# First-layer experts in pairs of tiles: weights stationary and staged per pair, four recurrences between the slots, part 1's rows loaded in two pieces

**Profile.** How to read it: one execution, slowest core, us unless ns; L and a number is a source line. 1 busy time by engine, 2 the same in 40 slices (tenths; PEclk the granted TensorE clock), 3 DMA queues, 4 the chain that set the end, 5 groups by cost and what they waited for, 6 DMA issues and landing times.

```text
span 396.9 us, 6279 instructions
## 1 busy us (share of the span) xinstructions
PE 376.7 (95%) x1853; PEld 278.9 (70%) x1853; DVE 268.6 (68%) x755; ACT 224.7 (57%) x447; POOL 219.9 (55%) x214
## 2 busy tenths in 40 slices
PE   8889888979999998999999999999999999999995
PEld 6674347868888887867667677667676676776772
DVE  5888986424434655359689589499597697766573
ACT  3676985535454577688574474664654734823321
POOL 4427777846533442456637639539358268267352
PEclk9957999999999999999999999999999999999999
DMA  7997411530022000060630500600601501404100
GB/s 225 252 324 305 110 41 55 150 87 28 21 67 61 28 20 15 21 235 26 231 89 1 210 32 0 241 0 14 228 0 30 212 0 55 187 0 168 75 26 27
DMA packets 26400, 38.70 MB, mean 98 GB/s; under 512 B 2640, under 2 KB 22608, under 8 KB 23936
## 3 DMA queue, kind: packets, MB, share of 16 engines
q1 hardware_dynamic: 24224, 33.87, 26.1%
q0 software_dynamic: 2144, 4.44, 3.4%
HBM read 29.22 MB, written 9.08 MB: 97 GB/s over the span
## 4 chain that ended last, share of the span: by engine, by line
PE 65%; DVE 14%; ACT 8%; DMA 5%; issue 4%; POOL 1%; SPq 1%; POOLq 0%; DVEq 0%; ACTq 0%
PE ps L967 11%; PE ps L958 7%; PE ps L956 7%; PE ps L957 7%; PE ps L858 6%; PE ps L838 4%; PE ps L840 3%; PE ps L839 3%; PE ps L868 3%; PE ps L942 3%; DMA sorted_sb<-sorted_rows 2%; PE ps L895 2%; ACT sorted_sb L496 2%; DVE score L1394 2%; DVE pr L1391 2%
## 5 line engine op out<-in xcount | busy, mean ns | idle before, releaser
L440 POOL TENSOR_TENSOR gu<-gu 128x512 f32<-128x512 f32 x64 | 84.0, 1318 | 86.6 <-DVE gu L1470 81.4
L956 PE MATMUL ps<-xc_round,w_round 128*128 128x512 f32 x144 | 82.8, 575 | 0.6 <-DVE gu L1458 0.5
L654 ACT ACTIVATE gu<-gu 128x512 f32<-128x512 f32 x64 | 40.3, 630 | 75.2 <-DVE gu L1470 75.1
L967 PE MATMUL ps<-gu,w2s 128*128 128x512 f32 x144 | 73.5, 593 | 0.5 <-POOL gu L440 0.5
L404 POOL DMA_INDIRECT home_y<-sorted_sb,home x35 | 34.1, 974 | 53.6 <-ACT sorted_sb L581 49.4
L958 PE MATMUL ps<-xc_round,w_rest 128*128 128x512 f32 x144 | 56.9, 395 | 0.0
L1470 DVE TENSOR_TENSOR gu<-ps,w_raw 128x512 f32<-128x512 f32 x64 | 43.8, 687 | 19.0 <-PE ps L958 18.4
L957 PE MATMUL ps<-xc_rest,w_round 128*128 128x512 f32 x144 | 56.5, 392 | 0.0
L1320 DVE TENSOR_TENSOR sx_rest<-ps,sx_round 128x128 fp32r<-128x128 f32 x35 | 10.2, 291 | 55.3 <-ACT sx_round L567 55.3
L576 ACT COPY h0T<-ps 128x512 f32<-128x512 f32 x35 | 20.6, 588 | 42.2 <-PE ps L868 42.1
L394 POOL DMA_INDIRECT sorted_rows<-sorted_sb,slot x32 | 34.7, 1083 | 15.8 <-issue 9.1
(11 more groups left out here) (202 smaller groups left out, 760.8 us busy)
## 6 DMA issues: line engine op xcount, KB each, us to landing
w_raw<-score_rows SPq DMA_DIRECT2D x8, 1024.0 KB, 5.4
sorted_sb<-score_rows SPq DMA_DIRECT2D x4, 1024.0 KB, 4.6
w0d<-score_rows SPq DMA_DIRECT2D x4, 1024.0 KB, 7.1
sorted_rows<-zero_rows SPq DMA_DIRECT2D x1, 2358.0 KB, 16.1
xa<-in_x SPq DMA_DIRECT2D x8, 256.0 KB, 5.1
w_raw<-in_gate_up SPq DMA_DIRECT2D x1, 2048.0 KB, 15.1
xnT<-home_y SPq DMA_DIRECT2D x8, 256.0 KB, 6.5
out_x<-xa SPq DMA_DIRECT2D x7, 256.0 KB, 2.4
```

Of the source, the lines that this page charges most:

```text
L440: pool.tensor_tensor(gu[:, e % RING, 1, :], gu[:, e % RING, 0, :], gu[:, e % RING, 1, :], ALU.mult).then_inc(s["m_h"], 1)
L654: nc.scalar.activation(gu[:, e % RING, 0, :], gu[:, e % RING, 0, :], ACT.Silu).then_inc(s["m_sg"], 1)
L956: pe.matmul(bank, w13_round[:, c], xc_round[par][:, :], start=True, stop=False)
L967: pe.matmul(ps[:, 3, :], w2s[:, w * P:(w + 1) * P], gu[:, e % RING, 1, :], start=(e == 0), stop=(e == E1)).then_inc(s["m_y"], 1)
```

**Old kernel.**

| | us |
|---|---|
| median of 3 runs (lowest to highest) | 399.29 (398.39 to 400.24) |
| the profiled execution's own time | 398.92 |
| its span, first to last instruction | 396.9 |
| first expert matmul begins | 57.1 |
| last down matmul of the first layer begins | 170.7 |

**Task.**

```python
x = L0_attn_x
xn = layernorm(x)
# layer 0: g, v, d = xn @ W.T + b;  a = 0.001 + 0.998 * sigmoid(d)
s = scan(h = a_t * h + sigmoid(g) * tanh(v))          # recurrence over 512 tokens
# experts: the best of 4 groups per token, both of its 2 experts (width 256)
w = macro_full[:, :, None] * micro_full               # one group per token is not zero
gate, up = silu(xn @ gate_w[e]), xn @ up_w[e]
y = sum_e w[t, e] * ((gate * up) @ down_w[e])
x = x + s * silu(y)
xn = layernorm(x)
# layer 1: linear attention, 8 experts (top 2 by softmax) and a shared one (width 128)
x = x + linear_attention(xn) * silu(moe(xn))
```

**Patch.** Sorted tiles come in pairs of one group: 19 pairs, 38 tiles. Part 0 holds 3 pairs, and part 1 is loaded in two pieces, 4 tiles and the other 28. A slot is now one expert of a pair (38 slots). Gate and up have the weights stationary (128 columns of them) and the pair's 256 rows moving, so that h0 comes out with the hidden features on partitions and no transpose is needed; the experts' weights are applied to the results, ScalarE the first's and VectorE the second's. The split of the group's gate and up weights is made for each pair, one pair in advance in two buffers (`round_w0` on ScalarE, `rest_of_w0` on VectorE). Four recurrences are done ahead of the slots and four inside slots 0 to 6. The tile numbers come from GpSimd's iota, and VectorE's order around the routing changes.

```diff
 GROUPS = 4
 EPG = 2
 F0 = 256
-FULL = PT[0] - GROUPS + 1
-FT = TILES + GROUPS - 1
-SORTED = FT
+W = 2
+WIDE = W * P
+FULL_W = PT[0] // W - GROUPS + 1
+SORTED_W = TILES // W + GROUPS - 1
+FULL = W * FULL_W
+SORTED = W * SORTED_W
+SOON = FULL + 2 * W
...
-T_GY = (23, 27)
-T_TURN = 27
+T_GY = (26, 30)
+T_TURN = 30
...
-LATE = 2
-TURN_AFTER = (2, 4)
+LATE = 4
+EARLY = SEQS - LATE
+LATE_KEEP, LATE_VALUE, LATE_TURN = (0, 1, 3, 4), (1, 2, 4, 5), (2, 3, 5, 6)
+OUTS_BEFORE_KEEP, ACTS_BEFORE_TURN = (4, 4, 6, 6), (7, 8, 11, 12)
...
-        w0_raw, w0_rest = in_one_place([[("w0_raw", [P, GROUPS * 2 * GU0], F32)]], [("w0_rest", [P, GROUPS * 2 * GU0], F32R)])
-        at, w0_round = in_one_place(
-            [[("at", [P, TPS, SEQ], F32)]], [("w0_round", [P, GROUPS * 2 * GU0], F32R)])
+        w0_raw = sb("w0_raw", [P, GROUPS * 2 * GU0])
+        at, w0_round, w0_rest = in_one_place(
+            [[("at", [P, TPS, SEQ], F32)]], [("w0_round", [P, 2, 2 * GU0], F32R), ("w0_rest", [P, 2, 2 * GU0], F32R)])
...
-            for h, n in enumerate((slice(0, FULL), slice(FULL, SORTED))):
-                sp.wait_ge(scattered[h], 16 * PT[h])
+            for h, n in enumerate((slice(0, FULL), slice(FULL, SOON), slice(SOON, SORTED))):
+                if h < PARTS:
+                    sp.wait_ge(scattered[h], 16 * PT[h])
                 sp.dma_start(sorted_sb[:, n, :], rows_t[:, n, :]).then_inc(sorted_in[h], 16)
...
+            pool.iota(token_i[:, :], pattern=[[P, SORTED]], base=1, channel_multiplier=1).then_inc(s["numbered"], 1)
+            pool.wait_ge(s["numbered"], 1)
+            pool.tensor_copy(token_no[:, :], token_i[:, :]).then_inc(s["numbered"], 1)
+            pool.wait_ge(s["numbered"], 2)
+            pool.tensor_copy(rows[:, :, P + EPG], token_no[:, 0:TILES]).then_inc(s["numbered"], 1)
...
+            def late_keep(q):
+                par, i = q % 2, q - EARLY
+                act.wait_ge(s["late_keep"], i + 1)
+                act.wait_ge(s["rec_scan"], q - 1)
+                nc.scalar.activation(td[:, par, :], ps[:, 4, :], ACT.Tanh, bias=a0bh[:, 2:3],
+                                     scale=0.5).then_inc(s["rec_keep"], 1)
+                act.wait_ge(s["late_gate"], i + 1)
+                nc.scalar.activation(tg[:, par, :], ps[:, 5, :], ACT.Tanh, bias=a0bh[:, 0:1],
+                                     scale=0.5).then_inc(s["rec_act"], 1)
+                act.wait_ge(s["rec_keep"], 2 * q + 1)
+                nc.scalar.activation(td[:, par, :], td[:, par, :], ACT.Identity, bias=half[:, 0:1],
+                                     scale=0.499).then_inc(s["rec_keep"], 1)
+
+            def late_value(q):
+                act.wait_ge(s["late_value"], q - EARLY + 1)
+                nc.scalar.activation(tv[:, q % 2, :], ps[:, 4, :], ACT.Tanh, bias=a0b[:, 1:2]).then_inc(s["rec_act"], 1)
...
-            def round_w0(g):
-
-                c = slice(2 * GU0 * g, 2 * GU0 * (g + 1))
-                nc.scalar.copy(w0_round[:, c], w0_raw[:, c]).then_inc(s["w0_rounded"], 1)
+            ahead_of = [act.alloc_register(f"act_group{par}") for par in range(2)]
+
+            def round_w0(p):
+                act.reg_load(ahead_of[p % 2], group_up[0:1, p:p + 1])
+                g = act.snap(ahead_of[p % 2], min_val=0, max_val=(GROUPS - 1) * 2 * GU0)
+                wait(act, "f_up", EPG * (p - 1))
+                nc.scalar.copy(w0_round[:, p % 2, :], w0_raw[:, bass.ds(g, 2 * GU0)]).then_inc(s["w0_rounded"], 1)
...
+            def sxT_out(p):
+                act.wait_ge(s["f_turned"], p + 1)
+                nc.scalar.copy(sx_round[:, p % 2, :], ps[:, 7, p % 2 * WIDE:(p % 2 + 1) * WIDE]).then_inc(s["f_xT"], 1)
+
+            def gate_silu(m):
+                act.wait_ge(s["f_gate"], m + 1)
+                wait(act, "f_h", m - 1)
+                nc.scalar.activation(sg0[:, m % 2, :], ps[:, m % 2, :], ACT.Silu).then_inc(s["f_sg"], 1)
+
+            def first_result(p):
+                act.wait_ge(s["f_down"], EPG * p + 1)
+                for t in range(W):
+                    n = W * p + t
+                    last = nc.scalar.activation(sorted_sb[:, n, 0:P], ps[:, 6, t * P:(t + 1) * P], ACT.Identity,
+                                                scale=sorted_sb[:, n, P:P + 1])
+                last.then_inc(s["f_y0"], 1)
+
+            def pair_slot(m):
+                p, e = divmod(m, EPG)
+                if e == 0 and p > 0:
+                    first_result(p - 1)
+                gate_silu(m)
+                if e == 0 and p + 1 < SORTED_W:
+                    sxT_out(p + 1)
+                    if p > 0:
+                        if p + 1 == FULL_W:
+                            act.wait_ge(s["group_ready"], PARTS)
+                        round_w0(p + 1)
...
+            def late_component(q, i):
+                bank, at, done = ((5, 1, "late_gate"), (4, 2, "late_value"), (4, 0, "late_keep"))[i]
+                pe.wait_ge(s["rec_act"], EARLY + 2 * (q - EARLY) + (1 if i == 1 else 0))
+                if i == 0:
+                    pe.wait_ge(s["rec_out"], OUTS_BEFORE_KEEP[q - EARLY])
+                pe.matmul(ps[:, bank, :], a0w[:, i * P:(i + 1) * P],
+                          xnT[:, q * SEQ:(q + 1) * SEQ], start=True, stop=True).then_inc(s[done], 1)
...
+            def group_at_hand(p):
+                pe.reg_load(at_hand[p % 2], group[0:1, p:p + 1])
+
+            def in_parts(bank, m, part):
+                p, e = divmod(m, EPG)
+                par = p % 2
+                x_round, x_rest = sx_round[:, p % 2, :], sx_rest[:, p % 2, :]
+                for c in range(F0 // P):
+                    to = ps[:, bank, c * WIDE:(c + 1) * WIDE]
+                    w = slice(part * GU0 + e * F0 + c * P, part * GU0 + e * F0 + (c + 1) * P)
+                    pe.matmul(to, w0_round[:, par, w], x_round, start=True, stop=False)
+                    pe.matmul(to, w0_round[:, par, w], x_rest, start=False, stop=False)
+                    last = pe.matmul(to, w0_rest[:, par, w], x_round, start=False, stop=True)
+                return last
+
+            def gate(m):
+                if m % EPG == 0:
+                    pe.wait_ge(s["f_xr"], m // EPG + 1)
+                    pe.wait_ge(s["w0_split"], m // EPG + 1)
+                in_parts(m % 2, m, 0).then_inc(s["f_gate"], 1)
+
+            def up(m):
+                in_parts(2 + m % 2, m, 1).then_inc(s["f_up"], 1)
+
+            def down(m):
+                p, e = divmod(m, EPG)
+                g = pe.snap(at_hand[p % 2], min_val=0, max_val=(GROUPS - 1) * D0)
+                pe.wait_ge(s["f_h"], m + 1)
+                wait(pe, ("f_y", "f_y0")[e], p + e)
+                for t in range(W):
+                    for c in range(F0 // P):
+                        last = pe.matmul(ps[:, 6, (e * W + t) * P:(e * W + t + 1) * P],
+                                         h0[:, e, c * WIDE + t * P:c * WIDE + (t + 1) * P],
+                                         w0d[:, bass.ds(g + e * F0 + c * P, P)],
+                                         start=(c == 0), stop=(c == F0 // P - 1))
                 last.then_inc(s["f_down"], 1)
 
-            def turn_rows_late(n):
-                pe.transpose(ps[:, 7, 0:P], sorted_sb[:, n, 0:P], ident).then_inc(s["f_turned"], 1)
-
-            def turn_h0_late(n):
-                pe.wait_ge(s["f_h"], n + 1)
-                for c in range(HC):
-                    last = pe.transpose(ps[:, 4, c * P:(c + 1) * P], h0[:, n % 2, c * P:(c + 1) * P], ident)
-                last.then_inc(s["f_hT"], 1)
-
-            def late_slot(n):
-                par = n % 2
-                gate(n, par)
-                if n + 1 < SORTED:
-                    turn_rows_late(n + 1)
-                up(n, par)
-                if n + 1 < SORTED:
-                    pe.reg_load(at_hand[1 - par], group[0:1, n + 1:n + 2])
-                if n > 1:
-                    down(n - 2, par)
-                pe.reg_mov(behind[par], at_hand[par])
-                if n > 0:
-                    turn_h0_late(n - 1)
+            def turn_rows(p):
+                for t in range(W):
+                    at_col = p % 2 * WIDE + t * P
+                    last = pe.transpose(ps[:, 7, at_col:at_col + P], sorted_sb[:, W * p + t, 0:P], ident)
+                last.then_inc(s["f_turned"], 1)
+
+            def pair_slot(m):
+                p, e = divmod(m, EPG)
+                gate(m)
+                if e == 0 and p + 1 < SORTED_W:
+                    if p + 1 == FULL_W:
+                        pe.wait_ge(sorted_in[1], 16)
+                    if W * (p + 1) == SOON:
+                        pe.wait_ge(sorted_in[2], 16)
+                    turn_rows(p + 1)
+                up(m)
+                if m > 0:
+                    if m == 1:
+                        pe.wait_ge(s["down0_in"], 16)
+                        pe.wait_ge(s["rec_out"], EARLY)
+                    down(m - 1)
+                if e == 1 and p + 1 < SORTED_W:
+                    if p + 1 == FULL_W:
```

(188 more changed lines are left out.)

110 lines of the change are left out of this document (38 added, 72 removed).

**Outcome.** New time over old: 1.022, so slower.

The changed kernel takes 408.52 us (median of 10, 404.68 to 410.05) against 398.84 us before it: the ratio is 1.022, with a 95% interval of 1.018 to 1.026. It is slower, by 1.8 to 2.6%; whether by more than 2% stays open. The ratios are formed from the single runs and so differ a little from the quotient of the medians. The profiled execution took 409.08 us with a span of 407.3 us.

A forecast was written before the change was run, and what follows sets the result against it. It took TensorE to bound the first layer's expert stage: from 76.5 us, 1.6 + 79.5 + 4.4 + 10.7 ends at 172.7 against 171, plus about 1, second layer untouched: 402.0 us, range 396 to 407.

The forecast's parts named there:

- slower as the likeliest side: Sign for the whole kernel: slower 0.46, against faster 0.27 and same 0.27.
- A slot is 2.41 us, a 256-column matmul 0.118.: First layer's expert slots on TensorE: twelve matmuls at 0.118, down 0.89, row transpose 0.11, estimated at 2.41 us.
- 38 slots for 35, five ahead of part 1's rows for eight, so the cheaper slots win nothing.: Expert stage: 38 half-slots replace 35 slots; only five, not eight, run before part 1; 33 at 2.41 = 79.5 us remain.
- Part 1's first piece lands near 76.5 us.: Load of part 1's first 4 tiles: about 3.2 us, landing near 76.5 us, 7 us ahead of before.
- Late recurrences 4.4 us behind the arrival.: Recurrences on TensorE after part 1's arrival: 4.4 us, a component being 0.91 us.
- TensorE is there by about 69 and waits: Ahead of part 1's arrival: TensorE is ready by about 69 us and waits for rows landing near 76.5.
- Second layer's preparation 10.7 us as before, plus about 1.: End of the stage: 10.7 us preparation as before, plus about 1 us for more VectorE and ScalarE work per slot.
- The last sequence's statistics come behind the slots on VectorE and GpSimd waits for them first, so at most half a microsecond is won there.: Serial scatters on GpSimd, begun at 28.40 us before: they wait for the last sequence's statistics, winning at most half a microsecond.
- the forecast end at 173.7: End of the first layer's stage: 172.7 us against 171, plus about 1 us for VectorE and ScalarE.
- The prediction's case for the other side: Expert stage: part 1 3 us earlier and 0.112 us matmuls end it 5 us sooner, total 395 us; faster 0.27.

**Why the prediction was wrong.**

The prediction said 402.0 us, 396 to 407, slower as the likeliest side; the kernel took 408.52 us, 1.022 of before. The side was right and the size was not: a loss of about 3 us was forecast and 9.7 were measured.

The main cause of the measured outcome: four recurrences were moved into the expert slots, two of them on TensorE's path behind the arrival of the second part of the sorted rows. From that arrival, in slot 4, to the start of slot 8 16.4 us go by, for 9.1 us of expert work. With two recurrences in the slots in place of four, and all else as changed, that stretch is 9.2 us and the kernel takes 401.78 us, 6.7 us less. With the second layer's first statistics two slots earlier as well it takes 398.87 us, 1.0018 of before (0.9988 to 1.0048), so that second cause is worth 2.9 us on top of the first, and the two together are the whole loss. A part of the loss differs between executions: three of the ten runs of the changed kernel took 404.68 to 405.79 us at a higher mean granted clock (0.965 to 0.970 for 0.953 to 0.962), and why is open.

Step by step:

- "A slot is 2.41 us, a 256-column matmul 0.118." Right: a pair takes 4.87 us in the steady slots, 2.44 a slot, at 0.12 us a matmul, where a slot of one tile was 2.82 to 2.84 us. The transposes of h0 (0.44 us a tile) are gone, and the work per column is no dearer in halves.
- "38 slots for 35, five ahead of part 1's rows for eight, so the cheaper slots win nothing." Right: behind the arrival stand 9.1 + 30 x 2.44 = 82.3 us of expert work, where there were 27 x 2.82 = 76.1 us, and that 6.2 us takes back more than the 4.2 us by which the rows came earlier than before.
- "Part 1's first piece lands near 76.5 us." It came at 79.7. The load itself took 3.19 us, as forecast (3.2). The scatters ended later than forecast: they began at 30.02 us in the profiled run where about 28 was expected, and spread over 44.2 us from first to last where they had taken 43.2. This term was 3.2 us too small. In the kernel with two late recurrences and the same order of the routing they began at 28.29 us and the rows came at 78.7, so that part of it (up to 1.7 us) may belong to the execution. The granted clock from 10 to 20 us goes with it: of the five traces with the new order, the two with 0.66 have the first scatter at 30.02 and 30.07 us, the three with 0.83 to 1.00 at 28.29 to 28.78. What sets the clock there was not tried.
- "Late recurrences 4.4 us behind the arrival." This is the step that failed: the recurrences cost 7.3 us there (16.4 less 9.1) and not 4.4. Their own matmuls were sized nearly right, 0.88 + 1.98 + 0.44 + 0.88 + 0.66 = 4.8 us. What the term put at nothing is the rest. TensorE came back from a 4.6 us wait at a granted clock of 0.50, and for about three microseconds everything took longer: 3.5 us for expert work of 1.8 (down 1.49 us for 0.89, a 256-column matmul 0.21 for 0.12, the two transposes 0.69 for 0.22), so 1.6 us more. And a recurrence's value and decay components share a bank, so the second waits for ScalarE's tanh of the first: 0.8 us. The last turn waits for tanh, product and scan (2.7 us in a row), but TensorE fills that time with a slot and stands still for only 0.1 us. The prediction counted the busy time of moved work and neither the waits that it makes nor the clock that it meets.
- "TensorE is there by about 69 and waits" was read as harmless. TensorE was there at 75.1 and waited 4.6 us, and that idle time was the very place for the recurrences: with two of them put back ahead of the slots the wait is 0.5 us and nothing is lost by the later slots. Moving them out of the prologue had won little; the slots began only 2.7 us earlier without them (54.4 for 57.1), though 12 components of 0.88 us had gone.
- "Second layer's preparation 10.7 us as before, plus about 1." Measured 11.4, right in sum. But a loss that can be had back was in it: VectorE now splits a group's weights in every second slot (1.22 us), its variances for the second layer came late, and TensorE stood 2.4 us in one slot for the chain VectorE, GpSimd, ScalarE. Asked for two slots earlier the wait goes, and with it, in the runs that were compared, a stretch of low clock behind it.
- "The last sequence's statistics come behind the slots on VectorE and GpSimd waits for them first, so at most half a microsecond is won there." The hold was named rightly and its size was not: GpSimd waited 9.64 us for the variances, and the first scatter began 1.6 us later than before (30.02 for 28.40). With the old order put back it began at 28.32, held by the zero fill of the sorted rows, and the rows came 0.8 us earlier. The four runs of that kernel (404.67 to 411.79 us) show no gain that can be told from their spread.
- The loading in two pieces is the one part of the change that pays in full: with one piece the kernel takes 414.95 us, 6.4 us more.

With 12 of the scatters left out, so that no wait for rows was left, the changed kernel still took 404.87 us, 3.7 us less than with them. So taking the wait away heals only a part: the recurrences' own work and their path through ScalarE and VectorE stay in the slots. Moving two of them gave 6.7 us.

The sum of the misses in the stage: 3.2 for the arrival, 2.9 for the recurrences, 1.2 for the expert work (82.3 us where 1.6 + 79.5 = 81.1 was forecast), less 0.3 for the preparation (11.4 for 11.7): 7.0 us, from the forecast end at 173.7 to the measured 180.7.

The prediction's case for the other side was summed wrongly: rows 3 us earlier and matmuls of 0.112 us (33 x 12 x 0.006 = 2.4 us) make 5.4 us, and taken from 402.0 that is 396.6 and not 395.

Two pages of the Trainium skill bear on this. "TensorE: Matmul & The Clock Gate", section "HAM oscillation — how this bites in real kernels", says that an array which waits for a transfer falls back to half rate, so that the work behind the wait starts slow; the trace agrees, with 0.50 granted from 80 to 82 us behind the 4.6 us wait. "GPSIMD Engine Reference", section "8. Key points", says that GpSimd is the only engine for indirect DMAs; the trace agrees in that all 32 scatters stand one behind another on it, 1.26 us apart at best (0.96 and 0.30 of issue).

**What to carry to other kernels.**

When work is moved from ahead of a wait to behind it, count it in full, with the path it makes through the other engines, and count the time it leaves as nothing if the wait then only gets longer. Look first for what ends the wait (here a row of serial scatters) and fill the time up to it; cheaper slots ahead of the wait only lengthen it. When an engine gets more work per slot, see which small operation of the next stage stands behind it in its list.

**What the runs showed of the hardware.**

- After 4.6 us of standing still, TensorE ran at a granted clock of 0.50 for about three microseconds; behind a wait of 0.5 us (two late recurrences) the matmuls took 0.12 us at once. At half the clock the work done in that stretch took about 1.6 us more, so the wait cost about a third more than its length.
- The same wait isn't always followed by the same clock. Behind 2.4 us of waiting ahead of the second layer the granted clock fell to 0.50 with two late recurrences (0.77, 0.50 and 0.87 from 146 to 152 us) and stayed at 1.00 with four. Behind the wait for the rows it was low for about three microseconds in the changed kernel, and from 78 us to past 84 with the routing's old order, behind a shorter wait (3.3 us).
- Matmuls of 256 columns with fp32r operands follow each other at 0.12 us and those of 512 columns at 0.235 us: half the columns for half the time, with a weight load for each matmul (152 for 152).
- A load of 4 tiles of sorted rows (262 KB) lands in 3.1 to 3.2 us, one of 32 tiles in 9.4 us; split in two, the second piece (28 tiles, 1,834 KB) still lands in 9.1 us.
- The granted clock from 10 to 20 us differed between executions of kernels whose programs are alike there (0.66, 0.83 and 1.00). This is left open.
